# Attention + MoE layer on one core: k projected before q, head sums from the fp32r bound, first q and v prepared during the projections, warm-up matmuls moved

## The chip, the cores and the metric

The kernel runs on one core of a Trainium2 chip. Its engines are TensorE (PE, matmuls; PEld is its weight load), VectorE (DVE), ScalarE (ACT), GpSimd (POOL) and SyncE (SP, which here issues transfers); 16 DMA engines move the data. Each engine works through its own list of instructions in order and waits on semaphores for the others. The metric is the device time of one execution in microseconds.

## The reference

The input `x` is [8, 1024, 128] float32. Per sequence, 16 heads of width 8:

```
qkv = x @ w_qkv ; q, k, v = ...            # w_qkv [128, 384]
attn = softmax((q * 8**-0.5) @ k^T)        # per head, 1024 x 1024
x1 = layernorm(x + (attn @ v) @ w_proj + b_proj)
shared = (silu(x1 @ sw1) * (x1 @ sw3)) @ sw2
gates: top 2 of 8 by sigmoid(x1 @ router_w^T) + router_bias, normalised
routed = sum_e gate_e * gelu(x1 @ ew1[e]) @ ew2[e]     # all 8 experts computed
out = layernorm(x1 + shared + routed)
```

## The kernel before

Everything is one launch with four blocks, one after the other. All five engines meet at the end of a block before any starts the next.

**Block 1, projections.** It goes through the 8 sequences ("batches", written `it * 2 + u`). `x` comes in transposed, [128 channels, 1024 tokens], into one of two buffers `x_sb` (issued by ScalarE, L319, once v of two batches earlier is done). TensorE makes q and k (L286: four fp32 matmuls of 512 columns, which the trace records as eight) and v (L291). ScalarE copies q and k into `qk_all` (L339) and v into `v_all` (L347). The softmax is computed without a maximum, so a bound is needed: `k_abs` is the largest |k| of each channel over the tokens (VectorE, L366), `bound = |q| * k_abs` (ScalarE, L330, type fp32r), and summed over the 8 channels of a head it bounds every score of that head. These *head sums* are a matmul with the 0/1 matrix `head_of` (TensorE, L306), from a bf16 copy `coarse` of the bound (VectorE, L383); VectorE takes their maximum (L385). Each `bound` is also stored to `q_rows` in DRAM (SP, L262) as the rows by which the scores get shifted. After the last batch the maxima are compared with `SAFE` and the number of heads over it is written to `loose` (L390 to L394).

In the order written out by hand, `bounds` of batch n-1 stands on ScalarE between the copies of q and k of batch n, and `bound_sums` of batch n-1 on TensorE behind v of batch n. For the last batch, `bounds` comes behind the copies of v.

Batch 0's q and k are also split into a high fp32r part and a rest (VectorE, L197, L199) and stored three times each as rows of `q_rows` and `k_rows` (SP, L208); the k rows of the first two groups of four heads are loaded back (`load_k`, L216).

**Block 2** runs only where `loose` is above zero (exact maxima). Here it is skipped: each engine loads `loose`, branches and meets the others.

**Block 3, attention.** TensorE starts with five warm-up matmuls (L776) while SP loads the first two groups of q (`load_q`, L701) and POOL widens v into `v_w` (`widen_v`, L755). Then units of [128 keys x 512 queries]: three score matmuls (L791) fill three banks, ScalarE takes the exponential of all three at once (L884), and four value matmuls (L808, recorded as eight) accumulate. At most two triples of scores run ahead of the exponentials. Gates and first layer norm of finished batches are worked in between.

**Block 4** is the rest of the layer for all chunks, bound by TensorE (L1020, L1039, L1042).

Of the kernel before, what the change touches and what calls it, by code (L numbers as in the profile page):

```python
# [12 lines left out]
P = 128  # L13
# [3 lines left out]
WARM_UP = 5  # L17
TAIL_WARM_UP = 3
# [55 lines left out]
def seq_postln_moe_kernel(nc: bass.Bass, xT, x, w_qkv, w_proj, b_proj, router_wT, router_bias,  # L74
# [32 lines left out]
    with ExitStack() as top:  # L107
# [83 lines left out]
        k_in = [sem(f"k_in{i}") for i in range(2)]  # L191
        K_LOADS = GROUP * 16
# [17 lines left out]

        def load_k(sp, g, u):

            if isinstance(g, int) and g == 0:
                sp.wait_ge(k_ones, 1)
            for j in range(GROUP):
                sp.dma_start(k_sb[ROWS * j:ROWS * j + SHIFT, u],  # L216
                             k_rows[bass.ds(g * GROUP + j, 1)].rearrange("h r n -> (h r) n")).then_inc(k_in[u], 16)

        with ExitStack() as ctx:
# [6 lines left out]
            coarse = sb("coarse", [C, 2, N], BF16, ctx=ctx)  # L226
            head_of = sb("head_of", [C, HEADS], BF16, ctx=ctx)
# [6 lines left out]
            coarse_out = sem("coarse_out", ctx)  # L234
# [7 lines left out]
            h_done = sem("h_done", ctx)  # L242
            qk_mm = sem("qk_mm", ctx)
            v_mm = sem("v_mm", ctx)
            qk_out = sem("qk_out", ctx)
            v_out = sem("v_out", ctx)
            shift_stored = [sem(f"shift_stored{i}", ctx) for i in range(2)]
# [8 lines left out]
            def _(sp):  # L256
                sp.dma_start(w_sb[:], w_qkv).then_inc(w_in, 16)

                def body(it, first, last):
                    for u in range(2):  # L260
# [6 lines left out]
                        if first and u == 1:  # L267
                            sp.wait_ge(k_stored, 16 * PRODUCTS)
                            load_k(sp, 0, 0)
                            load_k(sp, 1, 1)  # L270
                unrolled(B // 2, body)
                for u in range(2):
                    sp.wait_ge(shift_stored[u], B // 2 * 16)

            @block.tensor
            def _(pe):
                pe.wait_ge(w_in, 16)

                def body(it, first, last):
                    for u in range(2):  # L280
                        pe.wait_ge(x_in[u], count(it, 16, 16))
                        for s in range(2):

                            wait(pe, qk_out, count(it, 4, 2 * u + s - 1))
# [3 lines left out]
                            mm.then_inc(qk_mm, 1)  # L288
                        wait(pe, v_out, count(it, 2, u))
# [8 lines left out]
                pe.wait_ge(h_done, 1)  # L298
# [16 lines left out]
            def _(act):  # L315
# [7 lines left out]
                def bounds(it, u):  # L323

                    v = u % 2
# [4 lines left out]
                    act.activation(bound[:, v], qk_all[:, bass.ds(it * 2 + u, 1), 0].rearrange("p o n -> p (o n)"),  # L330
                                   ACT.Abs, scale=k_abs[:, v:v + 1]).then_inc(bound_out, 1)

                def body(it, first, last):
                    for u in range(2):
                        if not (last and u == 1):
                            load_x(*((it, 1) if u == 0 else (it + 1, 0)))
                        for s in range(2):
                            act.wait_ge(qk_mm, count(it, 4, 2 * u + s + 1))
# [3 lines left out]
                            if s == 0 and not (first and u == 0):  # L342
                                bounds(it, u - 1)
# [9 lines left out]
                bounds(B // 2 - 1, 1)  # L353

            @block.vector
            def _(dve):
                dve.memset(v_w[:], 0.0).then_inc(v_zero, 1)
# [3 lines left out]
                def body(it, first, last):  # L361
                    for u in range(2):
                        dve.wait_ge(qk_out, count(it, 4, 2 * u + 2))
# [5 lines left out]
                        if first and u == 0:  # L369
                            split_parts(dve, 0, 0, False)  # L370
                            split_parts(dve, 0, 1, False)
                        if not (first and u == 0):
                            largest(it, u - 1)
                    if last:
                        largest(it, 1)

                def largest(it, u):

                    v = u % 2
                    dve.wait_ge(bound_out, count(it, 2, u + 1))  # L380

# [828 lines left out]
```

## Time and profile before

| | us |
|---|---|
| three runs, median | 1322.92 (1322.6 to 1323.19) |
| profiled execution, its own time | 1322.59 |
| its span (first to last instruction) | 1321.0 |
| TensorE busy | 1246.4 (94%) |
| ScalarE busy | 1065.7 (81%) |
| VectorE busy | 473.9 (36%) |
| POOL busy | 100.1 (8%) |

The busy shares are averages over stages with different limits, so they are read stage by stage. Times in the trace count from the start of the span. In a timeline row, `xN` are N instructions merged, and the brackets give how long the engine was idle before them and what ended that. A DMA row stands where it is issued; its landing is told apart from it. The granted clock of TensorE is in the column PEclk: 0.50 is 1.2 GHz and 1.00 is 2.4 GHz.

### The profile page before, as it was taken

Reading aid. Unit: us, or ns where it says so; the run is one execution under the profiler, and the core shown is the slowest. Engines: PE = TensorE matmul, PEld = TensorE weight load, DVE = VectorE, ACT = ScalarE, POOL = GpSimd, SP = SyncE. Lnnn points to the kernel's source line nnn. Section 1 sums busy time; section 2 is a strip of 40 time slices with the busy share of each in tenths; the row PEclk is TensorE's granted clock in tenths of the full one; section 3 lists DMA queues with packets and bytes.
Section 4 is the critical chain, followed back from the end, with each engine's and each line's share of the span. In section 5 each row is a group of like instructions: output and inputs, shape, how many; then the busy total and the mean of one; then the engine's idle time right before and its main releaser. Section 6 shows DMA issues by size and latency. Waiting matters only on the chain. (4 is left out here: it accounts for less than half of the span.)

```text
span 1321.0 us, 19977 instructions
## 1 busy us (share of the span) xinstructions
PE 1246.4 (94%) x7964; PEld 489.4 (37%) x7964; DVE 473.9 (36%) x1309; ACT 1065.7 (81%) x937; POOL 100.1 (8%) x110
## 2 busy tenths in 40 slices
PE   7769999999999999999999999999997889999997
PEld 4422223332323332233223332333333556666664
DVE  4401102232322332232133223213123766777665
ACT  4559999999999999999999999999995333333332
POOL 0000001000000100000010000001000201111111
PEclk9979999999999999999999999999998899999999
DMA  6514211310412131041213104123001133333330
GB/s 210 157 47 152 64 45 61 113 37 29 130 31 61 53 113 37 29 133 35 59 49 113 37 29 133 29 62 104 29 9 65 64 132 123 121 136 143 141 138 24
DMA packets 45312, 108.23 MB, mean 82 GB/s; under 512 B 7456, under 2 KB 26784, under 8 KB 42144
## 3 DMA queue, kind: packets, MB, share of 16 engines
q1 hardware_dynamic: 44064, 102.72, 23.9%
q10 hardware_dynamic: 1152, 4.19, 0.9%
q8 instruction: 64, 1.05, 0.3%
q14 instruction: 32, 0.26, 0.1%
HBM read 73.08 MB, written 33.82 MB: 81 GB/s over the span
## 5 line engine op out<-in xcount | busy, mean ns | idle before, releaser
L884 ACT ACTIVATE p_sb<-psum 128x1536 f32<-128x1536 f32 (+1 forms) x683 | 919.6, 1617 | 17.2 <-PE psum L791 17.2
L808 PE MATMUL psum<-p_sb,v_w 128*32 128x512 f32 x4096 | 546.8, 606 | 0.1
L791 PE MATMUL psum<-q_sb,k_sb 32*128 32x512 f32 x2048 | 343.7, 495 | 25.7 <-ACT p_sb L884 23.6
L791 PEld LDWEIGHTS psum<-q_sb,k_sb 32*128 32x128 f32 x2048 | 128.2, 181 | 494.2 <-ACT p_sb L884 482.7
L913 DVE COPY o_sb<-psum 128x512 f32<-128x512 f32 x64 | 44.3, 692 | 367.1 <-PE psum L808 367.1
L1099 ACT ACTIVATE act_h<-psum 128x512 f32<-128x512 f32 x128 | 76.5, 598 | 119.6 <-PE psum L1020 118.0
L1020 PE MATMUL psum<-xh,w_hi 128*128 128x512 f32 x192 | 136.1, 709 | 7.9 <-POOL xl L997 7.9
L1042 PE MATMUL psum<-act_h,e 128*128 128x512 f32 x256 | 133.2, 604 | 7.9 <-DVE act_h L1123 7.9
L808 PEld LDWEIGHTS psum<-p_sb,v_w 128*32 128x32 f32 x4096 | 80.7, 108 | 126.7 <-issue 125.0
L916 DVE RECIPROCAL r_sb<-psum 128x16 f32<-128x16 f32 x64 | 16.5, 258 | 219.4 <-PE psum L816 219.4
L635 POOL TENSOR_TENSOR rstd<-ve,neg_half 128x4 f32<-128x4 f32 x32 | 38.9, 1216 | 578.0 <-DVE ve L563 578.0
L1020 PE MATMUL psum<-xh,w_lo 128*128 128x512 f32 x192 | 76.9, 400 | 0.0
L1020 PE MATMUL psum<-xl,w_hi 128*128 128x512 f32 x192 | 76.8, 400 | 0.0
L1090 ACT ACTIVATE sig<-psum 128x512 f32<-128x512 f32 x32 | 19.1, 597 | 66.8 <-PE psum L1020 66.8
L1042 PEld LDWEIGHTS psum<-act_h,e 128*128 128x128 f32 x256 | 48.4, 191 | 20.7 <-DVE act_h L1123 8.6
L1020 PEld LDWEIGHTS psum<-xh,w_hi 128*128 128x128 f32 x192 | 37.2, 194 | 44.2 <-issue 34.0
L1123 DVE TENSOR_TENSOR act_h<-act_h,parts 128x512 f32<-128x512 f32 x64 | 47.3, 743 | 17.5 <-ACT act_h L1099 17.4
L755 POOL COPY v_w<-va 128x256 f32<-128x256 f32 x32 | 12.8, 401 | 502.1 <-PE psum L808 502.1
L1020 PEld LDWEIGHTS psum<-xl,w_hi 128*128 128x128 f32 x192 | 37.2, 194 | 36.0 <-issue 34.4
L816 PE MATMUL psum<-ident,o_sb 128*128 128x128 f32 x256 | 42.0, 286 | 0.9 <-DVE o_sb L913 0.9
L1020 PEld LDWEIGHTS psum<-xh,w_lo 128*128 128x128 f32 x192 | 36.9, 192 | 8.7
L286 PE MATMUL psum<-x_sb,w_sb 128*128 128x512 f32 x64 | 31.2, 633 | 5.2 <-DMA x_sb<-in_xT 5.2
(101 smaller groups left out, 749.9 us busy)
## 6 DMA issues: line engine op xcount, KB each, us to landing
q_sb<-q_rows SPq DMA_DIRECT2D x32, 512.0 KB, 3.6
parts<-comb_rows SPq DMA_DIRECT2D x8, 2048.0 KB, 7.2
q_rows<-parts SPq DMA_DIRECT2D x24, 512.0 KB, 5.0
k_rows<-parts SPq DMA_DIRECT2D x24, 512.0 KB, 5.1
k_sb<-k_rows SPq DMA_DIRECT2D x128, 96.0 KB
q_sb<-comb_rows SPq DMA_DIRECT2D x8, 1024.0 KB, 4.6
k_sb<-comb_rows SPq DMA_DIRECT2D x8, 1024.0 KB, 6.8
x_sb<-in_xT ACTq DMA_DIRECT2D x8, 512.0 KB, 4.9
```

The source lines that it names most:

```text
L286: mm = pe.matmul(qk_ps[:, s, c * NC:(c + 1) * NC], w_sb[:, s * C:(s + 1) * C], x_sb[:, u, c * NC:(c + 1) * NC], start=True, stop=True)
L635: pool.tensor_tensor(rstd_2[:, which], ve_2[:, which], neg_half[:], ALU.pow).then_inc(std_out[which], 1)
L791: mm = pe.matmul(psum[:, i % (2 * TRIPLE)], k_sb[rows, u, t * P:(t + 1) * P].bitcast(F32R), q_sb[rows, u, c * NC:(c + 1) * NC].bitcast(F32 ...
L808: mm = pe.matmul(psum[32 * j:32 * j + 32, 6 + o % 2], v_w[:, u, t, j, :], p_sb[:, (first_unit + j) % P_RING, :], start=(t == 0), stop=(t = ...
L816: mm = pe.transpose(psum[:, 6 + o % 2, t * P:(t + 1) * P], o_sb[:, o % 2, t * P:(t + 1) * P], ident[:])
L884: act.activation(p_sb[:, at:at + len(units), :], psum[:, bank:bank + len(units), :], ACT.Exp).then_inc(exps, 1)
L913: dve.tensor_copy(o_sb[:, o % 2], psum[:, 6 + o % 2]).then_inc(o_out, 1)
L1020: mm = pe.matmul(psum[:, H_BANKS[n % 4]], w[:, cols], x_part[:, u % 2], start=(i == 0), stop=(i == 2))
L1042: mm = pe.matmul(y, e2[:, n - 1], act_h[:, (n - 1) % 4], start=False, stop=(n == E))
L1090: act.activation(sig[:, s % 2], psum[:, H_BANKS[2 * s % 4]], ACT.Tanh, scale=0.5).then_inc(sig_h, 1)
L1099: act.activation(act_h[:, e % 4], psum[:, H_BANKS[(2 * SB + e) % 4]], ACT.Gelu).then_inc(gelu_out, 1)
L1123: dve.tensor_tensor(act_h[:, e % 4], act_h[:, e % 4], comb_of(u, e), ALU.mult).then_inc(scaled, 1)
```

## The change

- On TensorE and ScalarE the order within a batch becomes k, q, v; `bounds` of a batch comes directly behind the copy of its q, ahead of the v copies; the head sums of batch n-1 stand between k and q of batch n.
- The bf16 copy `coarse` is gone; `head_of` is fp32r (cast once from `head_f`) and the sums read `bound` itself, which is then not overwritten before its sums are done.
- VectorE's `k_abs` waits for the copy of k alone; the split of k for the store moves into batch 1.
- SP issues `load_k` of the first two groups after `bound` of batch 2 instead of batch 1, and behind it the first two `load_q`, which the attention issued before. The wait for the last stores of `bound` moves from the end of block 1 to SP in block 2.
- POOL widens v of the first iteration in block 1, and `ident` is made first there.
- The five warm-up matmuls of 512 columns at the attention are gone; five of 128 columns stand at the start of block 1.

```diff
@@ sync, block 1
-                        if first and u == 1:
+                        if it == 1 and u == 0:
                             sp.wait_ge(k_stored, 16 * PRODUCTS)
                             load_k(sp, 0, 0)
                             load_k(sp, 1, 1)
+                            sp.wait_ge(q_stored, 16 * PRODUCTS)
+                            sp.wait_ge(shift_stored[0], 16)
+                            load_q(sp, 0, 0)
+                            load_q(sp, 1, 1)
                 unrolled(B // 2, body)
-                for u in range(2):
-                    sp.wait_ge(shift_stored[u], B // 2 * 16)
@@ tensor, block 1
+                pe.wait_ge(id_done, 1)
+                for _ in range(PROJECT_WARM_UP):
+                    pe.matmul(psum[:, 7, 0:P], ident[:], ident[:], start=True, stop=True)
                 pe.wait_ge(w_in, 16)
...
-                        for s in range(2):
-
-                            wait(pe, qk_out, count(it, 4, 2 * u + s - 1))
+                        for s in (1, 0):
+
+                            wait(pe, qk_out, count(it, 4, 2 * u + (1 - s) - 1))
...
+                            if s == 1 and not (first and u == 0):
+                                bound_sums(it, u - 1)
...
-                        if not (first and u == 0):
-                            bound_sums(it, u - 1)
...
-                    pe.wait_ge(coarse_out, count(it, 2, u + 1))
+                    if it == 0 and u == 0:
+                        pe.wait_ge(head_out, 1)
+                    pe.wait_ge(bound_out, count(it, 2, u + 1))
...
-                                       coarse[:, u % 2, c * NC:(c + 1) * NC], start=True, stop=True)
+                                       bound[:, u % 2, c * NC:(c + 1) * NC], start=True, stop=True)
@@ scalar, block 1
-                    wait(act, shift_stored[v], count(it + (u - v) // 2, 16, 0))
-                    wait(act, coarse_out, count(it, 2, u - 1))
+                    wait(act, shift_stored[u], count(it, 16, 0))
+                    wait(act, bound_mm, count(it, 2, u - 1))
+                    act.wait_ge(qk_out, count(it, 4, 2 * u + 2))
...
-                            if s == 0 and not (first and u == 0):
-                                bounds(it, u - 1)
+                        bounds(it, u)
...
-                bounds(B // 2 - 1, 1)
@@ vector, block 1
-                        dve.wait_ge(qk_out, count(it, 4, 2 * u + 2))
+                        dve.wait_ge(qk_out, count(it, 4, 2 * u + 1))
...
-                        if first and u == 0:
-                            split_parts(dve, 0, 0, False)
-                            split_parts(dve, 0, 1, False)
                         if not (first and u == 0):
                             largest(it, u - 1)
+                        if first:
+                            dve.wait_ge(qk_out, 2)
+                            split_parts(dve, 0, u, False)
...
-                    dve.tensor_copy(coarse[:, v], bound[:, v].bitcast(F32)).then_inc(coarse_out, 1)
@@ gpsimd, block 1
+                pool.wait_ge(v_zero, 2)
+                pool.wait_ge(v_out, 1)
+                for u in range(2):
+                    widen_v(pool, 0, u)
@@ sync, block 2
+                for u in range(2):
+                    sp.wait_ge(shift_stored[u], B // 2 * 16)
+                    sp.wait_ge(q_in[u], 16)
@@ tensor, block 3
-                for _ in range(WARM_UP):
-                    pe.matmul(psum[:, 7], ident[:], v_all[:, 0].rearrange("p g t c -> p (g t c)"),
-                              start=True, stop=True)
-                pe.wait_ge(v_zero, 2)
```

TensorE in the projections, two batches of the kernel before (`x_sb,w_sb` with 128x512: q, then k, two matmuls each; 128x128: v; `coarse,head_of`: head sums):

```order
L286 MATMUL psum<-x_sb,w_sb 128x512 x4
L291 MATMUL psum<-w_sb,x_sb 128x128 x8
L306 MATMUL psum<-coarse,head_of 16x512 x2
L286 MATMUL psum<-x_sb,w_sb 128x512 x4
L291 MATMUL psum<-w_sb,x_sb 128x128 x8
L306 MATMUL psum<-coarse,head_of 16x512 x2
```

The same place of the changed kernel, k first:

```order
L303 MATMUL psum<-x_sb,w_sb 128x512 x2
L324 MATMUL psum<-bound,head_of 16x512 x2
L303 MATMUL psum<-x_sb,w_sb 128x512 x2
L310 MATMUL psum<-w_sb,x_sb 128x128 x8
L303 MATMUL psum<-x_sb,w_sb 128x512 x2
L324 MATMUL psum<-bound,head_of 16x512 x2
```

The head sums of the batch before moved from behind v to between k and q.

ScalarE in the second and third batch before (`qk_all` copies, `bound`, `va` copies of v, the load of x):

```order
L339 ACTIVATE qk_all<-psum 128x1024
L330 ACTIVATE bound<-qk_all,k_abs 128x1024
L339 ACTIVATE qk_all<-psum 128x1024
L347 ACTIVATE va<-psum 128x256 x4
L319 DMA x_sb<-in_xT 128x1024
```

And now:

```order
L357 ACTIVATE qk_all<-psum 128x1024 x2
L348 ACTIVATE bound<-qk_all,k_abs 128x1024
L364 ACTIVATE va<-psum 128x256 x4
L337 DMA x_sb<-in_xT 128x1024
```

`bound`, there of the previous batch, is now of the same one, behind both copies.

SP in block 1 before:

```order
L262 DMA q_rows<-bound 16x8x1024
L208 DMA q_rows<-parts 16x8x1024 x3
L208 DMA k_rows<-parts 16x8x1024 x3
L262 DMA q_rows<-bound 16x8x1024
L216 DMA k_sb<-k_rows 24x1024 x8
L262 DMA q_rows<-bound 16x8x1024 x6
```

And now:

```order
L274 DMA q_rows<-bound 16x8x1024
L211 DMA q_rows<-parts 16x8x1024 x3
L211 DMA k_rows<-parts 16x8x1024 x3
L274 DMA q_rows<-bound 16x8x1024 x2
L224 DMA k_sb<-k_rows 24x1024 x8
L216 DMA q_sb<-q_rows 128x1024 x2
L274 DMA q_rows<-bound 16x8x1024 x5
```

One more store of `bound` stands ahead of the k loads, and the two q loads stand behind them.

## Rows read from the trace of the kernel before

**Rows 1.** Windows of two stages: stretch, length, busy time and instructions of each engine
```profile
0.00:62.25 62.25, 48.53 (x204) 28.23 (x204) 25.39 (x26) 32.63 (x52) 2.92 (x11) 1.00 0.57 186
...
80.58:1012.00 931.42, 899.27 (x6732) 274.20 (x6730) 235.88 (x756) 920.13 (x697) 43.41 (x58) 1.00 0.21 63
```

**Rows 2.** TensorE's waits up to 80 us: total, times, longest
```profile
PE psum L306 <- DVE coarse L383: 11.8, 8, 1.9
```

**Rows 3.** Timeline, one batch: start, length, engine, line, operation, [idle before, releaser]
```profile
48.80 0.60 PE L306 MATMUL psum<-coarse,head_of 128*16 128x512 bf16 x2 [1.42 <-DVE coarse L383]
...
49.34 3.70 PE L286 MATMUL psum<-x_sb,w_sb 128*128 128x512 f32 x8
...
51.35 1.02 ACT L339 ACTIVATE qk_all<-psum 128x1024 f32<-128x1024 f32 x1 [2.72 <-PE psum L286]
...
52.28 1.14 ACT L330 ACTIVATE bound<-qk_all,k_abs 128x1024 fp32r<-128x1024 f32 x1
...
52.87 1.95 PE L291 MATMUL psum<-w_sb,x_sb 128*128 128x128 f32 x16
...
54.36 1.22 DVE L366 TENSOR_REDUCE k_abs<-qk_all 128x1 f32<-128x1024 f32 x1 [3.71 <-ACT qk_all L339]
...
54.86 1.21 ACT L347 ACTIVATE va<-psum 128x256 f32<-128x256 f32 x4 [0.53 <-PE psum L291]
...
56.24 0.60 PE L306 MATMUL psum<-coarse,head_of 128*16 128x512 bf16 x2 [1.42 <-DVE coarse L383]
```

**Rows 4.** Chain of waits, last stage: start, length, what
```profile
1088.78 2.09 PE psum L1020 x9
```

**Rows 5.** Timeline, first batch, TensorE
```profile
5.21 5.45 PE L286 MATMUL psum<-x_sb,w_sb 128*128 128x512 f32 x8 [5.21 <-DMA x_sb<-in_xT]
...
10.50 1.95 PE L291 MATMUL psum<-w_sb,x_sb 128*128 128x128 f32 x16
```

**Rows 6.** Timeline, last batch and end of the first block
```profile
60.30 1.95 PE L291 MATMUL psum<-w_sb,x_sb 128*128 128x128 f32 x16
...
63.36 1.17 ACT L330 ACTIVATE bound<-qk_all,k_abs 128x1024 fp32r<-128x1024 f32 x1
...
66.17 0.60 PE L306 MATMUL psum<-coarse,head_of 128*16 128x512 bf16 x2 [1.91 <-DVE coarse L383]
...
68.65 0.15 DVE L394 CAST loose<-psum 1x1 int32<-1x1 f32 x1 [0.28 <-PE psum L312]
```

**Rows 7.** Landing of x loads (L319) and bound stores (L262); k stores; window 17:34
```profile
DMA to landing us min/median/max: 3.7/4.9/8.7
...
DMA to landing us min/median/max: 3.7/4.3/9.0
...
21.55 4.40 SPq L208 DMA_DIRECT2D k_rows<-parts  x3
...
17.00:34.00 17.00, 12.75 (x59) 7.49 (x59) 7.88 (x8) 9.76 (x19) 0.00 (x0) 1.00 0.93 312
```

**Rows 8.** Timeline, start of the attention
```profile
74.10 6.00 PE L776 MATMUL psum<-va,ident 128*128 128x512 f32 x10 [5.48 <-PEq L412]
...
80.58 5.48 ACT L884 ACTIVATE p_sb<-psum 128x1536 f32<-128x1536 f32 x4 [16.05 <-PE psum L791]
...
83.86 1.94 PE L808 MATMUL psum<-p_sb,v_w 128*32 128x512 f32 x8
...
85.72 0.80 PE L791 MATMUL psum<-q_sb,k_sb 32*128 32x512 f32 x3
...
88.27 1.07 PE L808 MATMUL psum<-p_sb,v_w 128*32 128x512 f32 x8
...
88.39 17.64 ACT L884 ACTIVATE p_sb<-psum 128x1536 f32<-128x1536 f32 x13 [0.38 <-PE psum L791]
```

**Rows 9.** Windows: columns as in rows 1, with PEclk, DMA share, GB/s
```profile
68.00:70.00 2.00, 0.18 (x2) 0.08 (x2) 0.45 (x4) 0.00 (x0) 0.00 (x0) 0.50 0.00 0
...
84.00:85.00 1.00, 1.00 (x8) 0.05 (x5) 0.00 (x0) 1.00 (x2) 0.00 (x0) 0.50 0.00 0
```

More of the change, by code:

```diff
@@ L191, in seq_postln_moe_kernel @@
         k_in = [sem(f"k_in{i}") for i in range(2)]
+        q_in = [sem(f"q_in{i}") for i in range(2)]
+        v_out = sem("v_out")
+        v_ready = sem("v_ready")
+        shift_stored = [sem(f"shift_stored{i}") for i in range(2)]
         K_LOADS = GROUP * 16
@@ L225, in seq_postln_moe_kernel @@
             bound = sb("bound", [C, 2, N], F32R, ctx=ctx)
-            coarse = sb("coarse", [C, 2, N], BF16, ctx=ctx)
-            head_of = sb("head_of", [C, HEADS], BF16, ctx=ctx)
+            head_f = sb("head_f", [C, HEADS], ctx=ctx)
+            head_of = sb("head_of", [C, HEADS], F32R, ctx=ctx)
             ones_h = sb("ones_h", [HEADS, 1], ctx=ctx)
@@ L245, in seq_postln_moe_kernel @@
             qk_out = sem("qk_out", ctx)
-            v_out = sem("v_out", ctx)
-            shift_stored = [sem(f"shift_stored{i}", ctx) for i in range(2)]
             id_one = sem("id_one", ctx)
@@ L336, in body @@
                             load_x(*((it, 1) if u == 0 else (it + 1, 0)))
-                        for s in range(2):
-                            act.wait_ge(qk_mm, count(it, 4, 2 * u + s + 1))
+                        for s in (1, 0):
+                            act.wait_ge(qk_mm, count(it, 4, 2 * u + (1 - s) + 1))
                             act.activation(qk_all[:, bass.ds(it * 2 + u, 1), s].rearrange("p o n -> p (o n)"),
@@ L442, in body @@
                                                  "p o n -> p (o n)")).then_inc(qk_in, 16)
+                for u in range(2):
+                    sp.wait_ge(shift_stored[u], B // 2 * 16)
+                    sp.wait_ge(q_in[u], 16)
                 with sp.If(sp.value_load(loose[:], min_val=0, max_val=HEADS) > 0):
                     rounds(sp, B, body)
+                    sp.wait_ge(m_store, GROUPS * 16)
+                    sp.wait_ge(s_mm, B * GROUP * TILES)
+                    for u in range(2):
+                        sp.dma_start(q_sb[:, u], q_rows[bass.ds(u * GROUP, GROUP)].rearrange(
+                            "h r n -> (h r) n")).then_inc(q_again, 16)
+                    sp.wait_ge(q_again, 32)
             @block.tensor
@@ L490, in _ @@
                 with dve.If(dve.value_load(loose[:], min_val=0, max_val=HEADS) > 0):
+                    for u in range(2):
+                        dve.wait_ge(shift_stored[u], B // 2 * 16)
                     dve.memset(shift[:].bitcast(F32), 0.0).then_inc(m_zero, 1)
@@ L497, in body @@
                 def body(b, first, last):
+                    if first:
+                        for u in range(2):
+                            pool.wait_ge(shift_stored[u], B // 2 * 16)
+                            pool.wait_ge(q_in[u], 16)
                     for g in range(GROUP):
@@ L665, in seq_postln_moe_kernel @@
             r_sb = sb("r_sb", [P, CT, GROUP], ctx=ctx)
-            q_in = [sem(f"q_in{i}", ctx) for i in range(2)]
-            v_ready = sem("v_ready", ctx)
             scores = sem("scores", ctx)
@@ L749, in _ @@
                                    pattern=[[1, E], [-1, E]], channel_multiplier=0).then_inc(consts, 1)
-                def widen_v(it, u):
-                    wait(pool, pv, count(it, STEPS, (u + 1) * STEPS // 2 - STEPS))
-                    src = v_all[:, bass.ds(it, 1), u].rearrange("p o t (j d) -> p (o t) j d", j=GROUP)
-                    pool.tensor_copy(v_w[:, u, :, :, 0:D], src).then_inc(v_ready, 1)
                 def body(b, first, last):
                     n = (b - 1) * CH
-                    widen_v(b * 2, 0)
-                    widen_v(b * 2, 1)
+                    for u in range(2):
+                        if not first:
+                            wait(pool, pv, count(b * 2, STEPS, (u + 1) * STEPS // 2 - STEPS))
+                            widen_v(pool, b * 2, u)
                     if not first:
@@ L765, in body @@
                         power(pool, n, 0)
-                    widen_v(b * 2 + 1, 0)
-                    widen_v(b * 2 + 1, 1)
+                    for u in range(2):
+                        wait(pool, pv, count(b * 2 + 1, STEPS, (u + 1) * STEPS // 2 - STEPS))
+                        widen_v(pool, b * 2 + 1, u)
                     if not first:
```

46 lines of the change are left out of this document (23 added, 23 removed).

## Prediction

> **What bounds the kernel now.** I read the stages first [rows 1]. In the attention, 80.58 to 1012, ScalarE is busy 920.13 of 931.42 us and TensorE 899.27: the exponentials set the pace. The change touches neither this stage nor the one behind it, so whatever the start wins or loses should shift the end by the same amount. In the projections, up to 62.25, neither is full (TensorE 48.53, ScalarE 32.63), so a loop of waits bounds them. The waits of TensorE up to 80 us name it: 11.8 us in 8 waits for VectorE's bf16 copy `coarse` ahead of the head sums [rows 2]. The timeline of one batch shows the ring [rows 3]: matmuls of q and k from 49.34, copy of q 51.35, bound of the *previous* batch 52.28, then the copy of k, the maximum over k 54.36, `coarse`, head sums 56.24. From sums to sums is 56.24 - 48.80 = 7.44 us. TensorE is through with v at 52.87 + 1.95 = 54.82 and idles 1.42.
>
> **Change part by part.**
> *The batch's period.* Afterwards the sums of batch n-1 stand between k and q of batch n and want `bound` of n-1 alone, which ScalarE makes straight after copying q. In such a loop TensorE is the slowest: q and k 3.53 (49.34 to 52.87), v 1.75 (1.95 less about 0.2 in which the next matmul overlaps, my estimate), sums 0.54 (48.80 to 49.34), together 5.8 us [rows 3]. ScalarE needs 1.02 + 1.02 + 1.14 + 1.21 = 4.4 for two copies, the bound and the v copies, VectorE twice 1.22 for two maxima (the second taken as long as the first). The sums get fp32r operands instead of bf16. Nine fp32r matmuls of 512 columns took 2.09 in the last stage, 0.23 each [rows 4], and the two bf16 ones take 0.54 with the gap behind them, so I cost this at nothing (at most 0.1 a batch). The bf16 copy and the maximum ahead of it leave the ring.
> Is `bound` of n-1 there in time? q of n-1 ends about 1.75 before v does. The copy, 1.02, and the bound, 1.14, start behind it, so it is ready 0.45 us after the end of v, while k of batch n takes 1.75. Covered by 1.3.
> Batch 0 ends v at 10.50 + 1.95 = 12.45, with the first matmuls at half speed [rows 5]. The swap of q and k leaves this. Seven periods: 12.45 + 7 x 5.8 = 53.05, where 62.25 was (60.30 + 1.95) [rows 6]. Gain without a stall: 9.2.
>
> *The transfers.* This is where I take something off. The stores of q, k and bound parts run 17 to 34 us, and x loads meanwhile take up to 8.7 us to land against 3.7 at best. Stores of `bound` take up to 9.0 [rows 7]. Between batches lie 7.4 us now and 5.8 then. An x load starts when v of two batches earlier is done, so it has one period, 5.8, to land. The load for batch 4 would be issued at 24.05 (12.45 + 2 x 5.8), among the k stores. At 8.7 it lands at 32.75, against 29.85 wanted: 2.9 late. A second path says the same: SP issues `bound` of batch 1 behind the k stores. These start when VectorE's split of k, now behind the first maximum, ends at about 19.6 (estimate: k of batch 1 is copied by 12.45 + 1.75 + 1.02 = 15.2, two maxima of 1.22 bring 17.7, and for a cast and a subtraction of as many columns I take 1.9). With 4.40 for three issues that is 24.0, where it was 25.95. At 9.0 it lands at 33.05. ScalarE needs it before it writes `bound` of batch 3, which it would do at 29.2. Sums of batch 3 then come at 34.3 instead of 31.65: 2.65 late. The two overlap, so I take 2.9 once. Bounds: 0 (each lands as the best did) and 7 (the delay comes again two batches on, where the q loads now stand).
> The two q loads and the eight k loads hold up SP's later bound stores. Behind them waits `bound` of batch 3, and ScalarE wants that landed only at batch 5. Inside the 0 to 7.
> The skill's page "DMA: Bandwidth & Descriptors" (Issuing engines are not separate DMA queues) says that transfers from SP and ScalarE share the same 16 engines. By that the x loads have no protection from the added q loads; were it otherwise, they would land in 3.7 and the 2.9 would go. The trace agrees with the page, 8.7 beside the stores, so I keep the 2.9.
>
> *The end of the stage.* Before, `bound` of the last batch comes only after the v copies, 63.36. Then `coarse`, sums at 66.17, and `loose` is written at 68.80: 6.55 after v [rows 6]. After, sums start 0.45 behind v and the remaining 68.80 - 66.17 = 2.63 follows: 3.1. Gain 3.45. The store of the last `bound`, now awaited by SP in the next block, is issued 0.5 after v and lands at about 4.8 by the median of 4.3 [rows 7]. The crossing from `loose` to the attention stays 74.06 - 68.80 = 5.26 and is begun at 3.1, so it ends at 8.4, and SP has 3.6 us of cover. With a landing of 9.0 it would end last and cost up to 1.5.
>
> *The attention's start.* Before: 74.06 to the first exponential at 80.58, 6.52 us, in which TensorE runs five warm-up matmuls (6.00) while q arrives [rows 8]. After, q and k have landed (issued in the projections) and POOL has widened v beside ScalarE's copies. Only three scores stand ahead: cold 0.80, plus the step to ScalarE, about 1.0. Gain 5.5.
> *Price of the cold TensorE.* The granted clock is 0.50 after the stage's idle time [rows 9], and is 1.2 GHz until TensorE has worked again. At that level eight value matmuls take 1.94 instead of 1.07 and three scores take 0.80 [rows 8]. But before, too, the clock was down at 84, 4 us after the warm-up. The row for 84:85 shows 0.50 [rows 9]. The first five exponentials take 88.39 - 80.58 = 7.81 where 17.64 / 13 x 5 = 6.8 would do. So most of the price is paid already. I take 0.3 more, bounds -0.5 and 1.5.
> The page "TensorE: Matmul & The Clock Gate" (HAM oscillation) holds that a matmul burst behind an idle gap starts at half clock, and wants TensorE kept warm. By that rule, removing the warm-up would cost the 1.5; by the row at 84 the warm-up didn't keep it warm, which makes it 0.3.
>
> *The head.* Five small warm-up matmuls on `ident` run between about 1.7 and 3.9, before w and x land (first matmul 5.21), and hide there. If they raise the clock at once, the slow first matmuls of batch 0 give back 1.75 us (the eight take 5.45 [rows 5] where later ones take 3.70 [rows 3]). If the 1.3 us gap cancels them, 0. Middle: 0.8.
>
> Sum: 9.2 - 2.9 + 3.45 + 5.5 - 0.3 + 0.8 = 15.75. The profiled execution took 1322.59 for a span of 1321.0, and it is 0.33 under the median. 1322.59 - 15.75 = 1306.8.
>
> **Rivals.**
> (a) No stall. The stores start up to 3 us earlier, for VectorE splits q first, and spread out. For: 5 MB in 17 us is near 312 GB/s, and after it the engines have room. Against: 93% of the transfer engines' time in that stretch [rows 7]. 1306.8 - 2.9 = 1303.9.
> (b) The queue bites twice. Batch 5's `bound` waits for batch 3's store, which SP issues only behind the q loads; each x load late again. 4 us more: 1310.8. For: 9.0 us landing once. Against: the median landing of x is 4.9 [rows 7], so the queue was free most of the time.
> (c) The loop doesn't get shorter. ScalarE holds the x load back or an in-order wait that I missed keeps the period at 7.4. Then only 3.45 + 5.5 + 0.5 remain: 1313.1. For: ScalarE issues the x loads from behind its waits. Against: 1.3 us of cover.
> (d) Slower. TensorE stays at 1.2 GHz in the attention, for it starts cold and with gaps. A step of four units then costs 1.94 + 4/3 x 0.80 = 3.0 us against ScalarE's 4/3 x 1.36 = 1.81, 0.4 lost per us. It outweighs the 15.8 from 40 us of cold on; 50 us give 1327. For: the clock fell once with the warm-up. Against: at that level TensorE has no gaps left, and at 88.27 eight value matmuls took 1.07 again [rows 8].
>
> **How the numbers follow.** Forecast with its own range (1304.8 to 1308.8) 0.52, (a) 0.16, (b) 0.18, (c) 0.10, (d) 0.02, rest 0.02. The range 1303.2 to 1311.3 takes in (a) and (b) and most of the unknown costs. A measurement of this kernel tells a change from none at about 0.2%, 2.6 us: faster 0.96, same 0.02, slower 0.02.
>
> **What would show it.** Head sums of neighbouring batches 5.8 us apart, one stretch of 2 to 3 us in which TensorE waits for x or `bound` near 30 to 34 us, last v ending near 55, `loose` 3.1 behind it, the first exponential 1.0 behind the block's start, five exponentials in about 8 us, and from the first one 931 us to the last stage and 309 in it, as before. I am wrong if the period isn't near 5.8, if the stall is over 5 us, or if the later stages change their length.

## The result and the profile after

The changed kernel took 1312.68 us, the median of four runs from 1308.68 to 1314.67, against 1323.06 before. The ratio is 0.9917 with a 95% interval of 0.9891 to 0.9943, so it is faster by some 10 us. The forecast was 1306.8 with a range of 1303.2 to 1311.3: the direction was right, the size was not. The median lies nearest to rival (c), 1313.1, but that is chance: its mechanism, a period left at 7.4 us, did not occur, as the rows below show. The runs of before lie within 1.4 us of each other (within 3 in all the comparisons below), those of the changed kernel within 6.

The profiled execution took 1314.67 for a span of 1312.8. It is the slowest of the four, 2.0 above their median, and the comparison below is against it. The page after, TensorE and ScalarE and the two groups that fill the attention:

```profile
PE 1247.5 (95%) x7964; PEld 491.1 (37%) x7964; DVE 469.0 (36%) x1302; ACT 1066.3 (81%) x937; POOL 100.1 (8%) x110
...
L902 ACT ACTIVATE p_sb<-psum 128x1536 f32<-128x1536 f32 (+1 forms) x683 | 919.6, 1617 | 12.1 <-PE psum L809 12.1
```

The exponentials take 919.6 us, and the span behind the first of them is 1312.8 - 70.28 = 1242.5, where it was 1321.0 - 80.58 = 1240.4. So the gain sits before the attention, 10.3 us, and 2.1 are lost again in it. TensorE's timeline of the projections shows how the 10.3 came about. The columns are start, length, engine, line, operation, and the idle time ahead in brackets:

```profile
1.55 2.50 PE L293 MATMUL psum<-ident 128*128 128x128 f32 x10 [1.55 <-POOL ident L414]
5.47 6.38 PE L303 MATMUL psum<-x_sb,w_sb 128*128 128x512 f32 x8 [1.42 <-DMA w_sb<-in_w_qkv]
11.68 1.95 PE L310 MATMUL psum<-w_sb,x_sb 128*128 128x128 f32 x16
...
17.36 1.95 PE L310 MATMUL psum<-w_sb,x_sb 128*128 128x128 f32 x16
...
23.04 1.95 PE L310 MATMUL psum<-w_sb,x_sb 128*128 128x128 f32 x16
25.55 1.98 PE L303 MATMUL psum<-x_sb,w_sb 128*128 128x512 f32 x4 [0.56 <-DMA x_sb<-in_xT]
...
29.54 1.95 PE L310 MATMUL psum<-w_sb,x_sb 128*128 128x128 f32 x16
...
34.28 0.64 PE L324 MATMUL psum<-bound,head_of 128*16 128x512 f32 x2 [0.67 <-ACT bound L348]
...
36.48 1.95 PE L310 MATMUL psum<-w_sb,x_sb 128*128 128x128 f32 x16
40.91 3.13 PE L303 MATMUL psum<-x_sb,w_sb 128*128 128x512 f32 x4 [2.49 <-DMA x_sb<-in_xT]
...
46.57 1.95 PE L310 MATMUL psum<-w_sb,x_sb 128*128 128x128 f32 x16
...
52.25 1.95 PE L310 MATMUL psum<-w_sb,x_sb 128*128 128x128 f32 x16
...
57.94 1.95 PE L310 MATMUL psum<-w_sb,x_sb 128*128 128x128 f32 x16
```

The v rows (L310) mark the batches. Where nothing is in the way they are 5.68 us apart (11.68, 17.36, 23.04, and 52.25, 57.94 at the end), where 7.44 lay from head sums to head sums in [rows 3]. But v of batch 3 starts 6.5 us after that of batch 2, v of batch 4 then 6.9 later, and batch 5 takes 10.1. The first eight projection matmuls last 6.38, where [rows 5] has 5.45. ScalarE's timeline shows what holds batches 4 and 5:

```profile
33.08 1.15 ACT L348 ACTIVATE bound<-qk_all,k_abs 128x1024 fp32r<-128x1024 f32 x1 [2.32 <-DMA q_rows<-bound]
33.22 0.36 ACTq L337 DMA_DIRECT2D x_sb<-in_xT  x1
...
70.28 5.48 ACT L902 ACTIVATE p_sb<-psum 128x1536 f32<-128x1536 f32 x4 [8.76 <-PE psum L809]
76.56 1.45 ACT L902 ACTIVATE p_sb<-psum 128x1536 f32<-128x1536 f32 x1 [0.80 <-PE psum L809]
79.16 1.45 ACT L902 ACTIVATE p_sb<-psum 128x1536 f32<-128x1536 f32 x1 [1.14 <-PE psum L809]
81.75 29.66 ACT L902 ACTIVATE p_sb<-psum 128x1536 f32<-128x1536 f32 x22 [1.14 <-PE psum L809]
```

`bound` of batch 3 waits 2.32 us for the store of batch 1's bound. The load of x stands behind it in ScalarE's list and is issued at 33.22, though v of batch 3 had ended at 31.49. It lands 7.6 later (next rows), and TensorE waits for it until 40.91. Just after that wait the granted clock falls. Landings of the two x loads issued between 33 and 39, and those of all eight, then windows, whose last three columns are PEclk, DMA share and GB/s:

```profile
DMA to landing us min/median/max: 7.6/7.6/7.6
...
DMA to landing us min/median/max: 3.8/5.7/7.6
...
41.00:42.00 1.00, 1.00 (x2) 0.40 (x3) 0.00 (x0) 0.00 (x0) 0.00 (x0) 0.80 0.99 397
...
42.00:45.00 3.00, 3.00 (x6) 1.28 (x5) 0.00 (x0) 0.92 (x1) 0.00 (x0) 0.50 1.02 419
...
81.00:82.00 1.00, 1.00 (x6) 0.40 (x6) 0.00 (x0) 0.25 (x1) 0.00 (x0) 0.50 0.00 0
82.00:83.00 1.00, 1.00 (x10) 0.20 (x8) 0.00 (x0) 1.00 (x1) 0.00 (x0) 0.72 0.00 0
```

The transfer engines are full (419 GB/s) while TensorE runs at 1.2 GHz, which stretches k of batch 5 to 3.13 us against 1.98. The wait alone does not bring the fall about. The kernel with late q loads, below, waits as long at the same place, and its k takes no longer than usual:

```profile
40.85 1.98 PE L299 MATMUL psum<-x_sb,w_sb 128*128 128x512 f32 x4 [2.49 <-DMA x_sb<-in_xT]
```

Of the seven traces with two buffers of each, four show a stretched k of batch 5 (3.06 to 3.56 us, after waits of 1.94 to 2.49) and three do not (1.98 or 1.99, after waits of 2.47 to 2.98). What decides it stays open.

At the attention's start TensorE is at the lower clock too: 0.50 until 82 to 83, 13 us after its first score, and ScalarE's gaps add up to 0.80 + 1.14 + 1.14 = 3.08 us, where they were 0.51 + 0.38 before.

### The profile page after: what moved, and what is told of

Read it like the earlier page. It is cut to its first block and busy times, and to the rows that moved or that the text cites. A ratio compares the mean times of both kernels' runs of the same rounds, so it can differ in the third digit from the quotient of the medians.

```text
span 1312.8 us, 19975 instructions
## 1 busy us (share of the span) xinstructions
PE 1247.5 (95%) x7964; PEld 491.1 (37%) x7964; DVE 469.0 (36%) x1302; ACT 1066.3 (81%) x937; POOL 100.1 (8%) x110
## 5 line engine op out<-in xcount | busy, mean ns | idle before, releaser
L902 ACT ACTIVATE p_sb<-psum 128x1536 f32<-128x1536 f32 (+1 forms) x683 | 919.6, 1617 | 12.1 <-PE psum L809 12.1
L1038 PEld LDWEIGHTS psum<-xh,w_hi 128*128 128x128 f32 x192 | 37.2, 194 | 44.2 <-issue 34.0
L303 PE MATMUL psum<-x_sb,w_sb 128*128 128x512 f32 x64 | 34.3, 667 | 4.6 <-DMA x_sb<-in_xT 3.0
```

The costliest lines, as they stand in the source:

```text
L303: mm = pe.matmul(qk_ps[:, s, c * NC:(c + 1) * NC], w_sb[:, s * C:(s + 1) * C], x_sb[:, u, c * NC:(c + 1) * NC], start=True, stop=True)
L902: act.activation(p_sb[:, at:at + len(units), :], psum[:, bank:bank + len(units), :], ACT.Exp).then_inc(exps, 1)
L1038: mm = pe.matmul(psum[:, H_BANKS[n % 4]], w[:, cols], x_part[:, u % 2], start=(i == 0), stop=(i == 2))
```

## Experiments

Each median is of four to eleven runs, taken in turn with the kernel before on the same chip (medians there 1322.6 to 1323.3). Batch times are distances between the ends of v in the trace. The gaps are those of ScalarE between the first exponentials.

| | median us | ratio, 95% | first 8 projections | batches 1 to 7 | `loose` to first exponential | gaps |
|---|---|---|---|---|---|---|
| before | 1323.06 | | 5.45 | 49.8 | 11.8 | 0.9 |
| changed | 1312.68 | 0.989 to 0.994 | 6.38 | 46.3 | 7.1 | 3.1 |
| changed again | 1313.52 | 0.991 to 0.994 | 5.56 | 45.5 | 6.9 | 3.1 |
| no head warm-up | 1309.54 | 0.988 to 0.991 | 5.66 | 45.5 | 6.2 | 0.8 |
| nine head warm-ups | 1310.79 | 0.989 to 0.992 | 4.24 | 44.2 | 6.0 | 1.0 |
| attention warm-up back | 1316.93 | 0.994 to 0.997 | 5.52 | 46.0 | 12.0 | 0.9 |
| gaps filled | 1311.23 | 0.989 to 0.992 | 5.93 | 46.3 | 7.5 | 1.7 |
| q loads late | 1312.83 | 0.991 to 0.994 | 5.68 | 45.3 | 9.9 | 2.4 |
| three x buffers | 1308.54 | 0.988 to 0.991 | 5.88 | 41.7 | 6.5 | 1.0 |
| three bound buffers | 1310.99 | 0.989 to 0.992 | 5.39 | 43.4 | 6.0 | 3.1 |
| three of both | 1306.56 | 0.986 to 0.989 | 6.72 | 39.8 | 7.8 | 1.7 |
| three of both, no head warm-up, gaps filled | 1305.66 | 0.985 to 0.988 | 5.66 | 39.7 | 6.5 | 1.9 |
| three of both, no block 2 | 1301.77 | 0.983 to 0.985 | 6.04 | 39.8 | 2.5 | 2.2 |
| before without attention warm-up | 1323.02 | 0.999 to 1.001 | 6.14 | 49.8 | 10.1 | 1.9 |

### The head warm-ups: none, and nine

```diff
-                pe.wait_ge(id_done, 1)
-                for _ in range(PROJECT_WARM_UP):
-                    pe.matmul(psum[:, 7, 0:P], ident[:], ident[:], start=True, stop=True)
```

> The changed kernel without the five head warm-up matmuls. Its profile had v of batch 0 end at 13.63 us where 12.45 was before. Theory H (the warm-ups moved the rise of the clock back): without them v of batch 0 ends near 12.5 again and the median falls by about 1 us from 1312.7. Rival (the moment of the rise varies from execution to execution, and the late landing of w at 5.42 instead of 4.76 took the rest): the end of v of batch 0 comes anywhere from 12 to 14 and the median stays within 1 us of 1312.7.

Without them the first eight projection matmuls took 5.66 us. In the nine traces with five warm-ups they took 5.39 to 6.72, in the four without 5.45 to 6.14 (the kernel before among these, whose head is the same in its two traces at 5.45 and 6.14). So the rival holds for the head: the length varies from execution to execution, and five warm-ups neither help nor harm it visibly. The median is 3.1 us lower. The two intervals overlap, and most of the difference between the traces lies in places that this edit doesn't touch (`loose` to the first exponential 6.2 against 7.1, gaps 0.8 against 3.1), so the edit isn't shown to have won it.

```diff
-PROJECT_WARM_UP = 5
+PROJECT_WARM_UP = 9
```

> The changed kernel with nine head warm-up matmuls instead of five, so that they run up to 5.6 us and meet the first projection. Theory B (the 1.4 us gap between the warm-ups and the first projection lets the clock stay at the lower level): it rises at 6 to 8 us instead of 9.6 to 11.6, and v of batch 0 ends at 11.5 to 12.3 instead of 12.6 to 14. Rival (the warm-ups on the identity do not count): the rise stays at 9 to 11.5 and v of batch 0 ends at 13 or later.

Nine warm-ups reach the first projection without a gap. TensorE's timeline:

```profile
4.69 1.06 PE L293 MATMUL psum<-ident 128*128 128x128 f32 x4
5.54 4.24 PE L303 MATMUL psum<-x_sb,w_sb 128*128 128x512 f32 x8
9.62 1.95 PE L310 MATMUL psum<-w_sb,x_sb 128*128 128x128 f32 x16
```

Here the eight take 4.24 and v of batch 0 ends at 11.57, earlier than in any other trace (12.4 to 14.0): theory B, in one trace. The moment at which the clock rises can only be inferred here from the length of the matmuls, for the column PEclk stands at 1.00 from 2 to 14 us in all traces. The median is 2 us under the changed kernel's, again with overlapping intervals.

### The attention's start: warm-ups back, gaps filled, and before without

```diff
             def _(pe):
+                for _ in range(5):
+                    pe.matmul(psum[:, 7], ident[:], v_all[:, 0].rearrange("p g t c -> p (g t c)"),
+                              start=True, stop=True)
```

> The changed kernel with the five 512-column warm-up matmuls put back at the attention's start. Theory C (the cold TensorE costs 2.2 us more in the first exponentials, 3.1 us of gaps against 0.9): the first exponential comes 6.5 instead of 1.0 us behind the block's start, the gaps fall to about 1 us, so the median is 5.5 - 2.2 = 3.3 us over 1312.7, near 1316. Rival (the gaps come from the order of the first scores and not from the clock): gaps stay at 3, the median is near 1318.

ScalarE's timeline with the warm-ups back:

```profile
73.90 5.48 ACT L905 ACTIVATE p_sb<-psum 128x1536 f32<-128x1536 f32 x4 [13.64 <-PE psum L812]
79.87 1.45 ACT L905 ACTIVATE p_sb<-psum 128x1536 f32<-128x1536 f32 x1 [0.49 <-PE psum L812]
81.73 19.00 ACT L905 ACTIVATE p_sb<-psum 128x1536 f32<-128x1536 f32 x14 [0.41 <-PE psum L812]
```

The gaps are 0.90 again, as before the change, and the median is 1316.93, where theory C had 1316. The first exponential stands 12.0 us behind `loose` instead of 7.1 and 6.9, so the warm-ups delay it by about 5 in these traces and save 2.2 of gaps. By the medians their removal wins 3.4 to 4.3 us net. The clock did not stay up: the value matmuls that start at 77.18 take 1.91 us again, as at 1.2 GHz.

```diff
                     mm.then_inc(scores, 1)
+                    for _ in range({1: 2, 2: 1}.get(k, 0)):
+                        pe.matmul(psum[:, 7, 0:P], ident[:], ident[:], start=True, stop=True)
```

> The changed kernel with three dummy matmuls on the identity (128 columns) in TensorE's two gaps behind the second and the third score triple. Theory C (cold and gaps keep the clock at 0.50 until 13 us after the start): with the gaps filled the clock rises earlier, by 77 to 79 instead of 82.6, and the exponentials' gaps fall from 3.1 to 1 to 2 us; median 1 to 2 us lower. Rival (the moment is set otherwise): rise as late, gaps 3 us, median unchanged or up by 0.3.

```profile
78.00:79.00 1.00, 1.00 (x11) 0.33 (x11) 0.00 (x0) 0.18 (x2) 0.00 (x0) 0.83 0.00 0
```

The clock rose between 78 and 79 in the window of this trace, 9 us after the first score instead of 13, and the gaps are 1.7. But kernels that start cold with nothing filled in show 0.8 to 3.1, so one trace says nothing about the filling, and the median 1311.23 doesn't either. Unclear.

The kernel before without its warm-ups (five matmuls at the attention deleted, nothing else):

> The kernel before without its five warm-up matmuls at the attention, nothing else. There q lands at 79.4 anyway and the first score comes 0.7 us earlier at the most. Theory C (a cold start costs 1 to 2.5 us of gaps more in the first exponentials): gaps of 2 to 3 us instead of 1.1, the median up by 0.5 to 1.5 us from 1322.9. Rival (the warm-ups' clock is lost again in the gaps, as at 83.9): gaps as before, the median 0.5 us lower.

```profile
79.65 5.48 ACT L881 ACTIVATE p_sb<-psum 128x1536 f32<-128x1536 f32 x4 [14.37 <-PE psum L788]
85.93 1.45 ACT L881 ACTIVATE p_sb<-psum 128x1536 f32<-128x1536 f32 x1 [0.80 <-PE psum L788]
88.53 12.42 ACT L881 ACTIVATE p_sb<-psum 128x1536 f32<-128x1536 f32 x9 [1.14 <-PE psum L788]
```

Gaps of 1.94 against 0.89, and a ratio of 0.9997 (0.9989 to 1.0006). The cold start costs about 1 us of gaps, and the first exponential comes 10.1 instead of 11.8 us behind `loose`, which gives it back. The first score waits there for the load of q (it starts at 78.82, and the first exponential at 79.65), so little of the warm-ups' 6 us could be won. There the warm-ups were worth nothing either way, and without them the runs spread over 3 us.

### The transfers: q loads, x buffers, bound buffers

```diff
@@ sync, block 1
-                            sp.wait_ge(q_stored, 16 * PRODUCTS)
-                            sp.wait_ge(shift_stored[0], 16)
-                            load_q(sp, 0, 0)
-                            load_q(sp, 1, 1)
@@ sync, block 3
-                            if not (first and h == 0):
-                                load_q(sp, 2 * it + u, u)
+                            load_q(sp, 2 * it + u, u)
+                            if not (first and h == 0):
                                 load_k(sp, 2 * it + u, u)
```

> The changed kernel with the two q loads back at the attention's start (nothing else undone). In the traces so far batch 5 waits for x: its load is issued at 31.8 to 33.2, when ScalarE comes past its wait for the store of batch 1's bound, and lands 7.6 us later beside the k and q loads. Theory Q (the added 1 MB of q loads makes that landing late): x of batch 5 lands in about 5 us, batch 5 takes 7 us instead of 9 to 10, v of the last batch ends 2 to 3 us earlier, and the attention's first score waits 5.3 us for q instead: median about 2.5 us over the changed kernel's 1312.7. Rival (the late issue alone does it, the k loads and bound stores fill the queues anyway): x of batch 5 still takes over 7 us, v of the last batch ends where it did, median 5 us over 1312.7.

Its load of x behind the wait is issued at 33.16 and lands 7.6 us later, as with the q loads. So the added q loads don't make that landing late, and the transfer theory Q falls. The stall in batch 5 is there all the same: 8.4 us, against 9.6 and 10.1 in the changed kernel's two traces, and the difference is mostly the clock, which did not fall here. The first exponential stands 9.9 behind `loose` instead of 7, so 2.8 to 3.0 are lost at that place in this trace. The median, 1312.83, is that of the changed kernel: the extra wait isn't visible in it beside a spread of 3.5 to 7 us, and neither theory's median came true.

```diff
-            x_sb = sb("x_sb", [C, 2, N], ctx=ctx)
+            x_sb = sb("x_sb", [C, 3, N], ctx=ctx)
...
-                    wait(act, v_mm, count(it, 2, u - 1))
+                    wait(act, v_mm, n - 3 + 1)
```

> The changed kernel with three x buffers, each x load issued one batch earlier. Theory X (the x loads of batches 3 and 5, which TensorE waited 0.56 and 2.49 us for, and the half clock from 41.6 to 45.0 behind the second wait, cost about 5 us): both waits go, the wait of ScalarE for the store of batch 1's bound (2.3 us) stays or grows, and the median falls by 3 to 4 us to about 1309. Rival (the queues carry the same bytes, so what x gains the stores lose): the wait on the store of bound grows by as much and the median stays within 1 us of 1312.7.

TensorE's v rows from batch 2 on, then ScalarE's wait:

```profile
22.68 1.95 PE L311 MATMUL psum<-w_sb,x_sb 128*128 128x128 f32 x16
...
28.36 1.95 PE L311 MATMUL psum<-w_sb,x_sb 128*128 128x128 f32 x16
...
35.97 1.95 PE L311 MATMUL psum<-w_sb,x_sb 128*128 128x128 f32 x16
...
41.64 1.95 PE L311 MATMUL psum<-w_sb,x_sb 128*128 128x128 f32 x16
...
ACT bound L352 <- DMA q_rows<-bound: 3.5, 2, 3.0
```

All periods are 5.7 but the one from 28.36 to 35.97, in which `bound` waits 3.0 us for the store. The loads still take 6 to 8 us to land, but with a batch more of lead nobody waits. Seven periods fall from 46.3 and 45.5 to 41.7, and the median by 4.1 and 5.0 us against the changed kernel's two: theory X. The wait for the store grew too, from 2.3 to 3.0, but by far less than x gained.

```diff
-            bound = sb("bound", [C, 2, N], F32R, ctx=ctx)
+            bound = sb("bound", [C, 3, N], F32R, ctx=ctx)
```

> The changed kernel with three buffers for bound and two for x. Theory L (ScalarE issues the x loads from behind its wait for the store of bound, so that one wait makes the next x late as well): the x load of batch 5 is issued at about 31.5 with v of batch 3, no longer at 33; it lands at 39 instead of 41, batches 4 and 5 together take 12.5 to 14 us where they took 16 to 17 in the changed kernel, and the median falls by 2 to 4 us. Rival (the x loads' own landing of 7 to 8 us against a period of 5.7 binds, whenever they are issued): the waits for x only spread over batches 3 to 6, the sum of the eight periods and the median stay within 1 us.

```profile
30.61 0.34 ACTq L337 DMA_DIRECT2D x_sb<-in_xT  x1
...
DMA to landing us min/median/max: 7.4/7.4/7.4
...
PE psum L303 <- DMA x_sb<-in_xT: 3.8, 5, 1.2
```

With the third bound buffer the load is issued at 30.61, 0.05 us after the end of v of batch 3, where it was 1.73 after it in the changed kernel. It still takes 7.4 to land. Of the five waits for x the first is batch 0's. The other four add up to 2.6 us where there were 3.1, and the longest is 1.15 instead of 2.49. Batches 4 and 5 take 13.4 together instead of 17.0 and 16.4.

Two things are in that difference. About 1.7 us is the earlier issue: theory L holds for the mechanism. Most of the rest is the clock, which didn't fall here. But it didn't fall either in the three traces with two bound buffers named above, and there the two batches took 15.3, 14.3 and 16.7. So the buffer isn't shown to have won that part. In the four traces with the clock up, the lateness of the issue and the landing beyond 5.68 add up to 3.6, 2.6, 5.0 and, here, 1.8, and the two batches are 4.0, 3.0, 5.3 and 2.0 longer than two periods: the two terms account for nearly all of it.

The median, 1310.99, is 1.7 and 2.5 under the changed kernel's two, with overlapping intervals: the 2 to 4 us of theory L are not shown in it. The 2.0 us of stall that are left in the two batches are the rival's part, landings of 7 us against a period of 5.7.

Both together:

> The changed kernel with three buffers for x and three for bound. With three x buffers alone one stall was left (batch 4 at 7.61 us, ScalarE waiting for the store of batch 1's bound). Theory S (that store is the last thing that binds, in batch 4): all seven periods become 5.68, v of the last batch ends at 13.0 + 7 x 5.68 = 52.8 (54.94 with three x buffers alone) and the median falls from 1308.5 to about 1306.6. Rival (the queues' bandwidth binds: 9 MB within 40 us): a stall of 1 to 2 us comes back at another batch, median 1308 to 1309.

```profile
12.02 1.95 PE L311 MATMUL psum<-w_sb,x_sb 128*128 128x128 f32 x16
...
51.80 1.95 PE L311 MATMUL psum<-w_sb,x_sb 128*128 128x128 f32 x16
```

51.80 - 12.02 = 39.78 for seven batches, 5.68 each, with no stall. Theory S, and the median is the 1306.6 that it gave. It lies beside the forecast's 1306.8 by luck: the forecast had 2.9 us of stall in it, and here there is none.

### The crossing into the attention

The path with exact maxima (block 2, skipped by these inputs) is left out, with three buffers of each; the waits for the last stores are back at the end of block 1.

> Three buffers for x and bound, and without block 2 (the path with exact maxima that these inputs skip; its branch, its code and one meeting of the engines are left out; the last stores of bound are awaited at the end of block 1 again). Theory J (the crossing from loose to the attention is the branch of TensorE over the skipped code, 3.5 to 4.8 us in the traces so far, and varies from execution to execution): the crossing falls from 5.3 to 6.7 us to under 1 us behind the landing of the last store, 1 us later than loose, so the median falls by 4 to 5 us and the spread of the runs narrows. Rival (the code of the attention has to be fetched in any case): the crossing stays over 4 us, median unchanged.

```profile
55.81 0.14 DVE L415 CAST loose<-psum 1x1 int32<-1x1 f32 x1 [0.28 <-PE psum L335]
...
58.46 5.48 ACT L799 ACTIVATE p_sb<-psum 128x1536 f32<-128x1536 f32 x4 [4.12 <-PE psum L706]
```

From `loose` to the first exponential it is 2.5 us instead of 7.8, and the median falls by 4.8, to 1301.77. The runs lie within 1.6 us. Theory J: most of the crossing is the skipped block itself. Its branch, the load of `loose`, its code and one meeting of the engines went together, so which of them costs the time isn't told apart. It isn't a version to use as it stands, for inputs with a large bound need that block.

### All parts, and the spread

Three of both, no head warm-up, gaps filled:

> Three buffers for x and bound, no head warm-up matmuls, three dummy matmuls in the gaps of the attention's start. If the parts add: v of batch 0 at 12.9 as without the head warm-up, all periods 5.68, gaps of the first exponentials 1 to 2 us: median 1305 to 1306, the best of all. Rival (the moment at which the clock rises varies by about 3 us at both places whatever is issued, and the dummies and the head do nothing): median as with three buffers each, within 0.7 us.

1305.66 us, ratio 0.9867 (0.9852 to 0.9882). It leaves nothing out, is the fastest of the versions that keep block 2, and its interval lies clear of the changed kernel's. Against three of both alone (1306.56) it isn't clearly better.

The changed kernel again:

> The changed kernel itself again, for its spread. Theory V (its six microseconds of spread come from the moments at which the clock rises, at the head and in the attention, and from the crossing before the attention, all three of which vary by execution): a second trace shows v of batch 0 anywhere from 12.6 to 14, the crossing from 5.3 to 6.7 and the first thirty exponentials from 41.2 to 43.4 us, and the runs lie from 1308 to 1315 again. Rival (one slow profile): runs within 1 us of each other, and the second trace equals the first.

Its six runs go from 1309.93 to 1316.71. So the rival falls, for the spread is the kernel's own. In its trace the head is short (5.56), the gaps are again 3.1, the way from `loose` to the first exponential is 6.9 and the seven batches take 45.5. Over the traces that issue five head warm-ups the first projections differ by 1.3 us. Over all traces without an attention warm-up the way from `loose` to the first exponential differs by 1.8 (6.0 to 7.8, block 2 kept and q early) and the gaps by 2.3. If they fell together they would cover most of the 6 us. That agrees with theory V but doesn't show it: these are mostly traces of different kernels, and the two of the changed kernel differ by 0.8, 0.2 and 0.0 in these places. A fourth candidate is the clock in batch 5, which costs 1.8 us where it falls. Which runs drew which values isn't recorded, for only one execution of each is profiled.

## Why the prediction was wrong

By its own steps, profiled execution against profiled execution:

- **Batch's period, right.** 5.8 was forecast, 5.68 measured. The fp32r sums cost nothing, and TensorE is the slowest of the ring, as argued.
- **The transfers, mis-sized: this is the largest miss.** 43.5 us were forecast for seven batches (7 x 5.8 + 2.9), 46.26 came (59.89 - 13.63). With 5.68 as the period the stall is 6.5 and not 2.9. The step that failed is "the two overlap, so I take 2.9 once".
  - Of the two waits that I named, the one for the store of batch 1's bound did occur, and at the time that I gave: I had it land at 33.05, and `bound` of batch 3 starts at 33.08. The other did not. x of batch 4 was to be 2.9 late, but it landed 6.6 us after its issue at 25.04, when v of batch 3 had just ended (31.49). Late were x of batch 3, by 0.56, and above all x of batch 5, by 2.49.
  - I had x of batch 5 issued when v of batch 3 ends and allowed it one period to land. ScalarE issues it from behind its wait for that store, 1.7 us late, and the landing takes 7.6 where a period is 5.7, 1.9 more. Then TensorE ran at 1.2 GHz for over 3 us, which cost another 1.8 (from k of batch 5 to k of batch 6 it is 48.36 - 40.91 = 7.45, not 5.68). With the 0.8 by which batch 3 is long, these make 6.2 of the 6.5. The clock's part I had left out altogether.
  - I named the q and k loads as a reason for a repeat; the run without the q loads there has 7.6 all the same. I had rival (b), the delay coming twice, at 1310.8 and 0.18, through the store of batch 3's bound. The repeat came through x. That ScalarE issues the x loads from behind its waits stands in the prediction as well, but as the reason for rival (c), and not in the sum. The bound of 7 held the 6.5.
- **Where the transfers meet.** The Trainium skill, "DMA: Bandwidth & Descriptors" (Issuing engines are not separate DMA queues), says that transfers issued by different engines run on the same 16 DMA engines and interleave. The trace agrees: the x loads that ScalarE issues between 25 and 39 us, beside SP's stores and loads, landed 6.6 to 7.6 us later, where the quickest of the eight takes 3.8.
- **The head, a guess that did not come.** 0.8 gained was forecast, and in this trace 1.2 is lost (v of batch 0 at 13.63 where 12.45 was). The "middle" between two bounds was no estimate: five warm-ups that end at 4.05 with 1.4 us of gap do nothing visible. Nor is the loss shown to be theirs. The second trace of the same kernel has 12.92, that without warm-ups 12.93, and the head's length varies by 1.3 us between traces.
- **End of the stage, right.** 3.1 forecast, 63.15 - 59.89 = 3.26 measured, and SP's wait for the last store hid as argued. (For the case that it didn't, the prediction says up to 1.5; its own numbers give 0.5 + 9.0 - 8.4 = 1.1.)
- **The crossing and the first score, 0.9 short.** From `loose` to the first exponential 5.26 + 1.0 was forecast, 70.28 - 63.15 = 7.13 measured. I took one trace's 5.26 for a constant. The traces that keep block 2 and load q early show 6.0 to 7.8 for the sum of the two.
- **Price of the cold TensorE, mis-sized.** 0.3 was forecast with a bound of 1.5, 2.2 measured. I argued that the kernel before paid most of it already because its clock had fallen at 84. It recovered soon, though (by 88.27). From a cold start TensorE was low until 82 to 83, 13 us behind its first score. This price isn't a constant either: other cold starts have gaps of 0.8 to 3.1 us, so they pay from nothing to the 2.2. The Trainium skill, "TensorE: Matmul & The Clock Gate" (HAM oscillation), has matmuls behind a long wait start at the lower clock and advises a loop that keeps TensorE warm. The trace agrees with the start, 0.50 from the first score at 69.44 on. I weighed that against one window and took the window. Still, keeping TensorE warm at that place delays the first exponential by about 5 us to save 2.2, and leaving the warm-ups out was the right trade, as the run with them back shows.

The sum of the misses, 2.8 + 2.0 (head, 0.8 + 1.2) + 0.2 + 0.9 + 1.9, is 7.8, and with 0.1 in what lies behind it the 7.9 between 1306.8 and 1314.67. In the second trace of the same kernel they are 2.0, 1.3, 0.2, 0.6 and 1.9, together 6.0 of 6.4. All five went the same way, and the range counted mainly the stall. The variation between executions wasn't in the range at all.

## What to carry to other kernels

When a loop gets shorter, set each buffer's refill against the new period, and look at what stands *behind* a waiting instruction in the same engine's list: a transfer issued from there starts late as well, and here that added 1.7 us to the 1.9 by which it was too slow for the shorter period. A third buffer for each of the two tiles was worth 6 to 7 us here, some two thirds of what the whole change brought. Before a constant is read off one trace (a crossing between blocks, the moment of a clock's rise), look whether a second execution shows the same.

## What the runs showed of the hardware

TensorE's clock rose late in the attention of the changed kernel. Its last gap there is this (timeline):

```profile
73.13 0.80 PE L809 MATMUL psum<-q_sb,k_sb 32*128 32x512 f32 x3 [0.55 <-ACT p_sb L902]
```

From there on it worked without one, and was still at 0.50 in 81:82. In the kernel before, within four microseconds of the start of the warm-ups at 74.10, the window was this:

```profile
77.00:78.00 1.00, 1.00 (x3) 0.50 (x3) 0.00 (x0) 0.00 (x0) 0.00 (x0) 0.97 0.75 229
```

Why it rose so late behind the score and value matmuls stays open. Further:

- A wait of 2 to 3 us did not always lose the clock: after waits of 1.94 to 2.98 us for x, k of batch 5 was stretched in four traces and not in three.
- Five short warm-up matmuls 1.4 us ahead of the real work left the first eight at 5.39 to 6.72 us; nine that reached it brought 4.24 in one trace.
- A skipped block cost about 5 us (4.8 of the median), its branch, code and one meeting of the engines together: with it left out, 2.5 instead of 7.8 us lie between `loose` and the first exponential, the wait for the last store among them.
- A 512 KB load of x landed 3.8 us after its issue at best and 7.6 beside SP's transfers, although it has ScalarE's queue to itself.
